# The first expert stage of a two-layer gated kernel: biases by a bf16 one-hot product on TensorE, two transpositions in one bank with one copy

## The chip, the cores and the metric

One core of one Trainium2 chip runs the whole program. The metric is the device time of one execution in microseconds; lower is better. Engines are named as in the profile: PE is TensorE, PEld its weight loads, DVE VectorE, ACT ScalarE, POOL GpSimd, SP the engine that issues most DMAs.

## The reference

The program computes two layers over 64 sequences of 64 tokens of width 256. Each layer is a mixer (attention among heads in the first, a scan over time in the second) and a feed-forward part, each added to the residual through a tanh gate. The part that is changed here is the feed-forward part of the first layer, 16 experts of which each token uses 6:

```python
def expert_step(y, params):
    W1, B1, W2, B2, W3, B3, c = params
    h = jax.nn.silu(xf @ W1.T + B1) * (xf @ W3.T + B3)
    out = h @ W2.T + B2
    return (y + c[:, None] * out, None)
```

W1 and W3 are 176 x 256, W2 is 256 x 176, c is the token's weight for the expert (zero where it isn't chosen). The second layer has 64 experts of width 96 without biases, 8 for each token.

## The kernel before, in words

The engines run lists of instructions of their own and meet at semaphores. Stages follow one another: A and B (projections and attention), G0 (routing of the first layer and its shared expert), H0 (its experts), M (scan of the second layer and its routing), H1 (its experts), I1 (the last sums).

**G0** goes over eight groups of 512 tokens. For a group, TensorE computes logits, ranks and the shared expert; VectorE normalises the rows (`normalised_rows`), chooses the experts, gives every choice a slot, and gates the shared expert's hidden rows (`shared_gated`, L1827); POOL sends each token's row to its slots with one indirect DMA for each choice (L779). VectorE's list for group g also holds work for groups g+1 to g+3, so that TensorE's products for one group stand beside VectorE's work for others. At the end VectorE works out which expert each tile of slots belongs to and which groups a tile needs. SP loads the expert weights and, at L586, the biases of all experts, the same row for all 128 partitions (`w_bias`).

**H0** goes over 208 tiles of 128 slots, all of one expert each, in a software pipeline written out step by step. In step j the engines do:

- TensorE: `tr(j)` two transpositions of the tile's rows (L1037, bank j%2); `turn(j-3)` two transpositions of the hidden values (L1052, banks 4 and 5); `up(j-1)` the product with W1 and W3, two f32 products of 352 columns (L1044, banks 2 and 3); `down(j-4)` two f32 products of 256 columns (L1061, banks 6 and 7), the bias B2 through a row of ones.
- ScalarE: a copy of each pair of transpositions to SBUF (L1330 `h_xT`, L1345 `h_hT`), the silu (L1340), and the result scaled by c (L1363).
- VectorE: `hidden(j-1)` adds the biases to the up product (L1912, from the bank and `w_bias` to `h_gu`), waits for the silu of the first half, multiplies (L1920); between the two it adds results of tokens whose choices are all in (`first_add_token`). For every fourth tile it also picks the weights c and the destinations.
- POOL: one indirect DMA for each tile sends the results to their tokens (L795). SP: loads four tiles of rows at a time into a ring of six slots (L648). ScalarE issues the loads of finished tokens (`token_in`, L1353), 28 of them.

Semaphores of the stage start with counts of 2 (or 8 for `y_done`), so that the first steps pass their waits. H1 is the same loop for the second layer, without biases; the code of the two stages is shared through functions `experts(L)`, with `L0` and `L1`.

Of the kernel before, what the change touches and what calls it, by code (L numbers as in the profile page):

```python
# [13 lines left out]
P = 128  # L14
# [57 lines left out]
def flamingo(nc, x, ctxT, gates, wqkvT, bqkv, woT, bo, gate0T, gate0b, exp0, exp0b, sh1T, sh3T, sh2T, shb, bs2,  # L72
# [10 lines left out]
    with ctx:  # L83
# [109 lines left out]
        with ExitStack() as st:  # L193
# [6 lines left out]
            h_xT = s_("h_xT", [P, 2, KC, P])  # L200
            h_sg = s_("h_sg", [P, 2, L0.H])
            h_h = s_("h_h", [P, 2, L0.H])
            h_hT = s_("h_hT", [P, 2, L0.NC, P])
            with ExitStack() as st1:
                s1 = sb_in(st1)
                s_b = s1("s_b", [P, CHOICES // 2 * D])
                s_x = s1("s_x", [P, 2, D])
                if nc.sbuf_base < g1_end:
                    s1("gap1", [P, (g1_end - nc.sbuf_base) // 4])
                w1_base = nc.sbuf_base  # L210
                w_all1 = s1("w_all1", [P, L1.E * L1.W])
                in_front = (nc.sbuf_top - big - w1_base) // (L1.W * 4)
            h_gu = s_("h_gu", [P, 2, 2 * L0.H])
# [7 lines left out]
            w_bias = s_("w_bias", [P, L0.E * 2 * L0.H])  # L221
# [246 lines left out]
        def _(sp):  # L468
# [107 lines left out]

            for s in range(2):
                sp.wait_ge(o_st[s], 16 * (NG // 2 + 1))
# [7 lines left out]
            load(w_bias[:], exp0b.partition_broadcast(P))  # L586
# [120 lines left out]
        n_load = {"A": 3, "H0": 4}  # L707
# [4 lines left out]
        def _(pool):  # L712
# [73 lines left out]
            def experts(L):  # L786

                q = lay[L.name]

                def body(b):  # L790
                    for s in range(TD):
                        i = TD * b + s
                        pool.wait_ge(q["y_done"], i + YB + 1)
                        pool.sem_inc(spacer, 1)
                        pool.indirect_dma_start(  # L795
                            y_d[L.name], bass.IndirectOffsetOnAxis(ap=h_ix[:, i % IX:i % IX + 1], axis=0),
                            result_buffer(L, i), None).then_inc(result_stored(L, i), 16)

                for b in range(0, L.tiles // TD):
                    body(b)  # L800
# [15 lines left out]
        def _(pe):  # L816

            for L in (L0, L1):
                for name in ("t_done", "u_done", "ht_done", "d_done"):
                    pe.sem_inc(lay[L.name][name], 2)  # L820
# [277 lines left out]
            experts(L0, w_all0)  # L1098
# [79 lines left out]
        def _(act):  # L1178
# [3 lines left out]
            for L in (L0, L1):  # L1182
                act.sem_inc(lay[L.name]["t_ready"], 2)
                act.sem_inc(lay[L.name]["ht_ready"], 2)
            act.sem_inc(lay["a"]["y_done"], YB)
# [136 lines left out]
            def experts(L):  # L1322
# [10 lines left out]
                def gate(i, s):  # L1333
                    if L.bias:
                        act.wait_ge(q["b_done"], i + 1)
                    else:
                        act.wait_ge(q["u_done"], i + 3)
                    act.wait_ge(q["h_done"], i + 1)
                    src = h_gu[:, s % 2, 0:L.H] if L.bias else ps[:, 2 + s % 2, 0:L.H]
                    act.activation(h_sg[:, s % 2, 0:L.H], src, ACT.Silu).then_inc(q["s_done"], 1)  # L1340

                def turn(i, s):
# [3 lines left out]
                             ps[0:h1, 4 + s % 2, 0:L.NC * P]).then_inc(q["ht_ready"], 1)  # L1346

# [8 lines left out]
                first_tokens = {step: t for t, step in sum_at["a"].items()} if L is L0 else {}  # L1356

                def result(i):
                    s = i % TD
                    result_free(act, L, i)  # L1360
                    act.wait_ge(q["ix_ready"], i // HB + 1)
                    act.wait_ge(q["d_done"], i + 3)
                    act.activation(result_buffer(L, i), ps[:, 6 + s % 2, 0:D], ACT.Copy,  # L1363
                                   scale=h_sum[:, s // HB, s % HB, 0:1]).then_inc(q["y_done"], 1)

                def body(b, first):
                    for s in range(TD):
                        j = TD * b + s
                        tr(j, s)
                        if not (first and s < 3):  # L1370
                            turn(j - 3, (s - 3) % TD)
                        if not (first and s < 1):
                            gate(j - 1, (s - 1) % TD)
                        if L is L0 and j >= 4:
                            result(j - 4)
                        if j in first_tokens:
                            token_in(first_tokens[j])

                act.preload_act_table(ACT.Silu)
                for b in range(L.tiles // TD):  # L1380
                    body(b, b == 0)
                n = L.tiles
                turn(n - 3, (n - 3) % TD)
                gate(n - 1, (n - 1) % TD)
                if L is L0:
                    result(n - 4)
                turn(n - 2, (n - 2) % TD)
                if L is L0:
                    result(n - 3)
                turn(n - 1, (n - 1) % TD)  # L1390
                if L is L0:
                    for i in range(n - 2, n):
                        result(i)

            experts(L0)
# [103 lines left out]
        def _(dve):  # L1499
            dve.sem_inc(sh_h, 2)  # L1500
            dve.sem_inc(lay["b"]["y_done"], YB)
            for L in (L0, L1):
                dve.sem_inc(lay[L.name]["h_done"], 2)
# [337 lines left out]

            no_rows_yet(L0)
# [18 lines left out]
            for g in range(NG):  # L1861
# [11 lines left out]
                if g + 3 < NG:  # L1873
                    normalised_rows(L0, g + 3)
            groups_needed(L0)
# [3 lines left out]
            def experts(L):  # L1879
# [18 lines left out]
                def place_of(m, nth):  # L1898
                    dve.drain()
                    if L is L0 and nth >= NB:  # L1900
                        dve.wait_ge(q["y_done"], YB + HB * (nth - 1))
# [7 lines left out]
                def hidden(i, s, e):  # L1909
                    if L.bias:  # L1910
                        dve.wait_ge(q["u_done"], i + 3)
                        dve.tensor_tensor(h_gu[:, s % 2, :], ps[:, 2 + s % 2, 0:2 * L.H],  # L1912
                                          w_bias[:, bass.ds(e * 2 * L.H, 2 * L.H)], ALU.add).then_inc(q["b_done"], 1)
                        for t, part in adds_at.get(i, []):
                            first_add_token(t, part)
                        dve.drain()
                    src = h_gu[:, s % 2, L.H:2 * L.H] if L.bias else ps[:, 2 + s % 2, L.H:2 * L.H]
                    dve.wait_ge(q["ht_done"], i + 1)
                    dve.wait_ge(q["s_done"], i + 1)
                    dve.tensor_tensor(h_h[:, s % 2, 0:L.H], src, h_sg[:, s % 2, 0:L.H], ALU.mult)\  # L1920
# [57 lines left out]
                last = [None] * 4  # L1978

                def body(b, first):  # L1980
                    known = last + [None] * TD
                    for s in range(TD):
                        j = TD * b + s
                        if not (first and s < 1):
                            hidden(j - 1, (s - 1) % TD, known[s + 3])
                        if L.bias and s % 4 == 0:
                            known[s + 4:s + 8] = four_experts(dve, L, TD // 4 * b + s // 4)
# [11 lines left out]
                    last[:] = known[TD:]  # L1999
# [7 lines left out]
                hidden(n - 1, (n - 1) % TD, last[3])  # L2007
# [11 lines left out]
            dve.memset(h_hT[:], 1.0)  # L2019
            dve.wait_ge(in_sem, 16 * n_load["H0"])  # L2020
# [205 lines left out]
```

## Time and profile before

| | us |
|---|---|
| median of 2 runs | 2034.15 (2031.23 to 2037.07) |
| span of the profiled execution | 2033.8 |
| PE busy in it | 1667.8 (82%) |
| PEld | 1230.8 (61%) |
| DVE | 1143.7 (56%) |
| ACT | 793.7 (39%) |
| POOL | 1035.7 (51%) |
| H0 in it, first transposition to last result | 554.7 to 1078.0 |

No time beside its span is given for the profiled execution. Busy shares are averages over stages that have different limits; a stage's own limit is read from that stage's stretch. The clock that a stretch was granted is given as a share of 2.4 GHz (0.50 is 1.2 GHz).

### The profile page before, as it was taken

The numbers are of one execution on the slowest core, as the hardware profiler recorded it, in microseconds if no ns is written. First come the engines' busy times: TensorE is split into PE (matmuls) and PEld (weight loads), VectorE is DVE, ScalarE is ACT, GpSimd is POOL, SyncE is SP. The second block draws the span as 40 slices with busy tenths as digits, with TensorE's granted clock in tenths as the row PEclk, the third lists the DMA queues.
The fourth block names the chain that finished last, engine by engine and source line by source line (L and its number), as shares of the span: only waits on it lengthen the run. The fifth ranks groups of instructions, "written<-read, shape, count | busy, mean of one in ns | idle before, by whom it ended". The sixth has DMA issues, their size and how long they took to land. (4 is left out here: it accounts for less than half of the span.)

```text
span 2033.8 us, 36331 instructions
## 1 busy us (share of the span) xinstructions
PE 1667.8 (82%) x9306; PEld 1230.8 (61%) x9306; DVE 1143.7 (56%) x3507; ACT 793.7 (39%) x2194; POOL 1035.7 (51%) x1023
## 2 busy tenths in 40 slices
PE   7988986888699999999996556654169999999992
PEld 3465664555377777777773223332159988887882
DVE  3132345665544566666665656677435577777764
ACT  3411222222145545454454334432135554554441
POOL 5040006577753333333331265777777666666652
PEclk9999997998899999999997778766579999999996
DMA  9836647993476778778433136333956678888874
GB/s 302 261 106 157 159 124 253 347 344 111 154 280 226 270 270 289 274 285 279 156 133 113 62 119 249 127 131 119 385 189 204 196 256 277 279 279 279 279 256 166
DMA packets 244105, 444.72 MB, mean 219 GB/s; under 512 B 92560, under 2 KB 174608, under 8 KB 241168
## 3 DMA queue, kind: packets, MB, share of 16 engines
q1 hardware_dynamic: 168352, 237.46, 36.6%
q0 software_dynamic: 47856, 147.81, 20.0%
q10 hardware_dynamic: 27712, 57.28, 8.4%
q8 instruction: 79, 1.29, 0.3%
q14 instruction: 106, 0.87, 0.1%
HBM read 281.09 MB, written 237.60 MB: 255 GB/s over the span
## 5 line engine op out<-in xcount | busy, mean ns | idle before, releaser
L1044 PE MATMUL ps<-w_all,h_xT 128*128 x2112 | 550.1, 384 | 0.3 <-ACT h_xT L1330 0.3
L1061 PE MATMUL ps<-w_all,h_hT 89*128 (+1 forms) x1472 | 411.7, 384 | 20.4 <-DVE h_y L1927 18.4
L795 POOL DMA_INDIRECT y_b<-h_y,h_ix x314 | 316.7, 1009 | 165.2 <-issue 111.5
L1044 PEld LDWEIGHTS ps<-w_all,h_xT 128*128 128x128 f32 x2112 | 347.1, 193 | 47.9 <-issue 3.8
L795 POOL DMA_INDIRECT y_a<-h_y,h_ix x208 | 202.2, 972 | 301.8 <-ACT h_y L1363 290.1
L779 POOL DMA_INDIRECT xs_b<-h_x,slot_of x256 | 260.7, 1018 | 169.6 <-DVE slot_of L1758 92.5
L1061 PEld LDWEIGHTS ps<-w_all,h_hT 89*128 89x128 f32 (+1 forms) x1472 | 270.9, 192 | 84.4 <-issue 28.8
L1330 ACT COPY h_xT<-ps 128x256 f32<-128x256 f32 x528 | 194.5, 368 | 191.6 <-PE ps L1037 188.6
L779 POOL DMA_INDIRECT xs_a<-h_x,slot_of x192 | 192.2, 1001 | 119.1 <-issue 57.6
L1037 PE MATMUL ps<-ident,h_x 128*128 128x128 f32 x912 | 177.6, 276 | 30.6 <-DMA h_x<-xs_b 30.4
L1037 PEld LDWEIGHTS ps<-ident,h_x 128*128 128x128 f32 x912 | 128.1, 142 | 84.1 <-issue 20.2
L1912 DVE TENSOR_TENSOR h_gu<-ps,w_bias 128x352 f32<-128x352 f32 x208 | 109.2, 525 | 121.2 <-PE ps L1044 115.3
L1052 PE MATMUL ps<-ident,h_h 128*88 128x128 f32 (+1 forms) x736 | 167.5, 274 | 8.6 <-DVE h_h L1920 8.6
L1340 ACT ACTIVATE h_sg<-h_gu 128x176 f32<-128x176 f32 x208 | 72.8, 350 | 258.7 <-DVE h_gu L1912 258.7
L1345 ACT COPY h_hT<-ps 96x128 f32<-96x128 f32 (+1 forms) x528 | 161.9, 307 | 9.3 <-PE ps L1052 9.3
L1927 DVE TENSOR_SCALAR h_y<-ps,h_sum 128x256 f32<-128x256 f32 x314 | 149.4, 476 | 24.8 <-DMA y_b<-h_y,h_ix 20.3
L1920 DVE TENSOR_TENSOR h_h<-ps,h_sg 128x96 f32<-128x96 f32 x320 | 81.7, 255 | 95.9 <-ACT h_sg L1340 91.8
L978 PE MATMUL ps<-h_y,e_w 128*128 128x512 f32 (+1 forms) x192 | 99.2, 672 | 33.3 <-DVE e_h L1827 33.3
L1340 ACT ACTIVATE h_sg<-ps 128x96 f32<-128x96 f32 x320 | 80.0, 250 | 83.6 <-PE ps L1044 82.8
L1920 DVE TENSOR_TENSOR h_h<-h_gu,h_sg 128x176 f32<-128x176 f32 x208 | 71.2, 342 | 57.3 <-PE ps L1052 21.7
L1363 ACT ACTIVATE h_y<-ps,h_sum 128x256 f32<-128x256 f32 x208 | 95.0, 457 | 1.4 <-PE ps L1061 1.3
L1052 PEld LDWEIGHTS ps<-ident,h_h 128*88 128x88 f32 (+1 forms) x736 | 88.0, 123 | 12.0 <-DVE h_h L1920 11.3
(266 smaller groups left out, 2238.5 us busy)
## 6 DMA issues: line engine op xcount, KB each, us to landing
xs_b<-void_d SPq DMA_DIRECT2D x40, 1128.0 KB
h_x<-xs_b SPq DMA_DIRECT2D x80, 564.0 KB
h_c<-y_a ACTq DMA_DIRECT2D x28, 768.0 KB, 5.4
h_x<-xs_a SPq DMA_DIRECT2D x34, 564.0 KB, 4.4
xs_a<-void_d ACTq DMA_DIRECT2D x16, 1128.0 KB, 14.0
w_all<-in_exp SPq DMA_DIRECT2D x6, 2560.0 KB, 21.6
h_x<-y_b SPq DMA_DIRECT2D x28, 512.0 KB
s_b<-y_b SPq DMA_DIRECT2D x28, 512.0 KB
```

Of the source, the lines that this page charges most:

```text
L779: pool.indirect_dma_start(xs_d[L.name], bass.IndirectOffsetOnAxis(ap=slot_of[:, g * GT + j, k:k + 1], axis=0), h_x[:, g % NB, j, :], None) ...
L795: pool.indirect_dma_start(y_d[L.name], bass.IndirectOffsetOnAxis(ap=h_ix[:, i % IX:i % IX + 1], axis=0), result_buffer(L, i), None).then_i ...
L1037: m = pe.transpose(ps[:, s % 2, c * P:(c + 1) * P], rows[:, s % HB, c * P:(c + 1) * P], ident[:])
L1044: m = pe.matmul(ps[:, 2 + s % 2, 0:2 * L.H], h_xT[:, s % 2, c, :], w_all[:, bass.ds(e * L.W + c * 2 * L.H, 2 * L.H)], start=(c == 0), stop ...
L1052: m = pe.transpose(ps[0:h1, 4 + s % 2, j * P:(j + 1) * P], h_h[:, s % 2, j * h1:(j + 1) * h1], ident[:])
L1061: m = pe.matmul(ps[:, 6 + s % 2, 0:D], h_hT[0:w, s % 2, j, :], w_all[0:w, bass.ds(e * L.W + L.up0 + j * D, D)], start=(j == 0), stop=(j == ...
L1330: act.copy(h_xT[:, s % 2].rearrange("p c n -> p (c n)"), ps[:, s % 2, 0:D])\
L1340: act.activation(h_sg[:, s % 2, 0:L.H], src, ACT.Silu).then_inc(q["s_done"], 1)
L1345: act.copy(h_hT[0:h1, s % 2, 0:L.NC, :].rearrange("p j n -> p (j n)"), ps[0:h1, 4 + s % 2, 0:L.NC * P]).then_inc(q["ht_ready"], 1)
L1912: dve.tensor_tensor(h_gu[:, s % 2, :], ps[:, 2 + s % 2, 0:2 * L.H], w_bias[:, bass.ds(e * 2 * L.H, 2 * L.H)], ALU.add).then_inc(q["b_done" ...
L1920: dve.tensor_tensor(h_h[:, s % 2, 0:L.H], src, h_sg[:, s % 2, 0:L.H], ALU.mult)\
L1927: dve.tensor_scalar(result_buffer(L, i), ps[:, 6 + s % 2, 0:D], h_sum[:, s // HB, s % HB, 0:1], None, ALU.mult)\
```

## The change

All of it concerns the first expert stage (`L0`). The biases of an expert become a third product into the up product's accumulator: its weights are `b_sel`, for each expert a 128x128 matrix with ones in rows e, 32+e and 64+e; its moving operand is `b_row`, 128 rows of 352 bf16, of which rows 0 to 15, 32 to 47 and 64 to 79 hold the f32 biases of the 16 experts split into three bf16 parts. `bias_rows` builds both on VectorE in G0, after the list for group 4; SP loads the biases three times into 16 partitions each (`b_f`) at the start of G0, in place of the broadcast. The silu and the multiplication now read the accumulator.

The transpositions of tile j and of the hidden values of tile j-3 go to the two halves of one bank, and one ScalarE copy (128x512) takes both to `h_pair`. The row of ones for B2 is now a column of `h_h0`, so that it comes with the transposition (89 columns in the first half). The initial counts of the stage's semaphores go. The list of TensorE for a step stays in its order.

```diff
+            h_pair = s_("h_pair", [P, 2, 2 * D])
+            h_h0 = s_("h_h0", [P, 2, L0.NC, L0.MH + 1])
...
-            w_bias = s_("w_bias", [P, L0.E * 2 * L0.H])
+            b_sel = s_("b_sel", [P, L0.E, P], BF16)
+            b_row = s_("b_row", [P, 2 * L0.H], BF16)
+            b_f = s_("b_f", [P, 2, 2 * L0.H])
+            b_h = s_("b_h", [P, 2 * L0.H], BF16)
...
+            for k in range(3):
+                load(b_f[32 * k:32 * k + L0.E, 0, :], exp0b.rearrange("(e n) -> e n", e=L0.E))
...
-            load(w_bias[:], exp0b.partition_broadcast(P))
...
-        n_load = {"A": 3, "H0": 4}
+        n_load = {"A": 3, "G0": 6}
...
+            def first_experts():
...
+                def turn(i):
+                    pe.wait_ge(q["h_done"], i + 1)
+                    for k in range(L0.NC):
+                        w = h1 + (1 if k == 0 else 0)
+                        m = pe.transpose(ps[0:w, (i + 3) % 2, D + k * P:D + (k + 1) * P], h_h0[:, i % 2, k, 0:w], ident[:])
+                    m.then_inc(q["ht_done"], 1)
+                def up(i, e):
+                    pe.wait_ge(q["t_ready"], i + 1)
+                    out_ = ps[:, 2 + i % 2, 0:2 * L0.H]
+                    pe.matmul(out_, b_sel[:].rearrange("p e n -> p (e n)")[:, bass.ds(e * P, P)], b_row[:],
+                              start=True, stop=False)
+                    for c in range(KC):
+                        m = pe.matmul(out_, h_pair[:, i % 2, c * P:(c + 1) * P],
+                                      w_all0[:, bass.ds(e * L0.W + c * 2 * L0.H, 2 * L0.H)],
+                                      start=False, stop=(c == KC - 1))
+                    m.then_inc(q["u_done"], 1)
+                def down(i, e):
+                    if i >= 2:
+                        pe.wait_ge(q["y_done"], i - 1)
...
+                for j in range(L0.tiles + 4):
+                    if j < L0.tiles:
+                        tr(j)
+                    if 0 <= j - 3 < L0.tiles:
+                        turn(j - 3)
+                    if 0 <= j - 1 < L0.tiles:
+                        up(j - 1, known[j - 1])
...
+                    if j >= 4:
+                        down(j - 4, known[j - 4])
...
+                def pair(j):
+                    if j < L0.tiles:
+                        act.wait_ge(q["t_done"], j + 1)
+                    if j >= 3:
+                        act.wait_ge(q["ht_done"], j - 2)
+                    if j >= 5:
+                        act.wait_ge(q["d_done"], j - 4)
+                    elif j >= 2:
+                        act.wait_ge(q["u_done"], j - 1)
+                    act.copy(h_pair[:, j % 2, :], ps[:, j % 2, :]).then_inc(q["t_ready"], 1)
+                def gate(i):
+                    act.wait_ge(q["u_done"], i + 1)
+                    if i >= 2:
+                        act.wait_ge(q["h_done"], i - 1)
+                    act.activation(h_sg[:, i % 2, :], ps[:, 2 + i % 2, 0:L0.H], ACT.Silu).then_inc(q["s_done"], 1)
...
+            def bias_rows():
+                dve.wait_ge(in_sem, 16 * n_load["G0"])
+                dve.memset(b_row[:], 0.0)
+                dve.tensor_tensor(b_f[:, 1, 0:L0.E], ident[:, 0:L0.E], ident[:, 32:32 + L0.E], ALU.add)
+                dve.drain()
+                dve.tensor_tensor(b_f[:, 1, 0:L0.E], b_f[:, 1, 0:L0.E], ident[:, 64:64 + L0.E], ALU.add)
+                dve.drain()
+                dve.tensor_copy(b_sel[:], b_f[:, 1, 0:L0.E].unsqueeze(2).to_broadcast([P, L0.E, P]))
+                dve.drain()
+                for k in range(3):
+                    part = slice(32 * k, 32 * k + L0.E)
+                    for i in range(k):
+                        dve.tensor_copy(b_h[part], b_f[part, 0, :])
+                        dve.drain()
+                        dve.tensor_tensor(b_f[part, 0, :], b_f[part, 0, :], b_h[part], ALU.subtract)
+                        dve.drain()
+                    dve.tensor_copy(b_row[part], b_f[part, 0, :])
+                dve.drain()
...
                 if g + 3 < NG:
                     normalised_rows(L0, g + 3)
+                if g == 4:
+                    bias_rows()
...
-                def hidden(i, s, e):
-                    if L.bias:
-                        dve.wait_ge(q["u_done"], i + 3)
-                        dve.tensor_tensor(h_gu[:, s % 2, :], ps[:, 2 + s % 2, 0:2 * L.H],
-                                          w_bias[:, bass.ds(e * 2 * L.H, 2 * L.H)], ALU.add).then_inc(q["b_done"], 1)
+                def hidden(i, s):
+                    if L is L0:
+                        dve.wait_ge(q["s_done"], i + 1)
+                        if i >= 2:
+                            dve.wait_ge(q["ht_done"], i - 1)
+                        dve.tensor_tensor(h_h0[:, i % 2, :, 0:L.MH],
+                                          ps[:, 2 + i % 2, L.H:2 * L.H].rearrange("p (k n) -> p k n", k=L.NC),
+                                          h_sg[:, i % 2, :].rearrange("p (k n) -> p k n", k=L.NC), ALU.mult)\
+                           .then_inc(q["h_done"], 1)
                         for t, part in adds_at.get(i, []):
                             first_add_token(t, part)
```

## Rows read from the trace of the kernel before

**Rows 1.** Table by stretches: length, busy PE, PEld, DVE, ACT, POOL, clock, DMA, GB/s.

```profile
650.00:700.00 50.00, 50.00 (x242) 38.30 (x241) 23.88 (x66) 24.91 (x80) 19.38 (x21) 1.00 0.74 258
...
900.00:950.00 50.00, 50.00 (x242) 38.26 (x242) 30.07 (x80) 25.05 (x81) 19.39 (x20) 1.00 0.79 279
```

**Rows 2.** Timeline of one step of H0, TensorE: start, duration, engine, line, operation.

```profile
802.20 0.39 PE L1037 MATMUL ps<-ident,h_e 128*128 128x128 f32 x2
...
802.42 0.38 PE L1052 MATMUL ps<-ident,h_h 128*88 128x128 f32 x2
...
802.64 1.35 PE L1044 MATMUL ps<-w_all,h_xT 128*128 x4
...
803.82 1.03 PE L1061 MATMUL ps<-w_all,h_hT 89*128 x4
...
804.69 0.38 PE L1037 MATMUL ps<-ident,h_e 128*128 128x128 f32 x2
```

**Rows 3.** Groups by shape, 560 to 1073 us: count, busy, mean ns, idle.

```profile
L1912 DVE TENSOR_TENSOR h_gu<-ps,w_bias 128x352 f32<-128x352 f32 x207 | 108.7, 525 | 121.2 <-PE ps L1044 115.3 <-issue 4.2
...
L1363 ACT ACTIVATE h_y<-ps,h_sum 128x256 f32<-128x256 f32 x204 | 93.1, 457 | 0.1
...
L1345 ACT COPY h_hT<-ps 88x256 f32<-88x256 f32 x205 | 76.3, 372 | 0.0
...
L1330 ACT COPY h_xT<-ps 128x256 f32<-128x256 f32 x206 | 74.7, 363 | 2.6 <-issue 2.2 <-DMA y_a<-h_y,h_ix 0.5
```

**Rows 4.** Timeline of G0's last third and of H0's start, VectorE and TensorE.

```profile
487.38 1.38 DVE L1643 TENSOR_SCALAR h_x<-x_res,mean,rstd 128x256 f32<-128x256 f32 x4
...
488.68 1.40 DVE L1827 SCALAR_TENSOR_TENSOR e_h<-ps,e_b,e_sg 128x512 f32<-128x512 f32 x2
...
489.48 6.60 PE L978 MATMUL ps<-h_y,e_w 128*96 128x512 f32 x8 [5.34 <-DVE e_h L1827]
...
554.68 0.69 PE L1037 MATMUL ps<-ident,h_e 128*128 128x128 f32 x2 [2.91 <-DVEq L442]
```

**Rows 5.** Groups by shape of TensorE, 0 to 600 us: two bf16 products.

```profile
L959 PE MATMUL ps<-r_m,ones_h 128*128 128x16 bf16 x48 | 2.8, 170 | 0.0
...
L967 PE MATMUL ps<-r_acc_h,ones_h 16*128 16x208 bf16 x1 | 0.3, 347 | 9.1 <-DVE r_acc_h L1785 9.1
```

**Rows 6.** Table by stretches, around the product of 208 columns.

```profile
551.00:560.00 9.00, 5.16 (x12) 2.85 (x13) 3.88 (x13) 1.97 (x3) 6.88 (x7) 0.50 1.07 383
```

**Rows 7.** Timeline of that stretch, TensorE: two transpositions.

```profile
555.54 0.68 PE L1037 MATMUL ps<-ident,h_e 128*128 128x128 f32 x2 [0.17 <-issue]
```

**Rows 8.** Groups by shape of VectorE and of ScalarE, whole span.

```profile
L1690 DVE CAST r_m<-r_hot 128x64 bf16<-128x64 f32 x8 | 1.7, 207 | 0.6
...
L1785 DVE CAST r_acc_h<-r_acc 128x320 bf16<-128x320 f32 x1 | 0.5, 498 | 0.1
...
L2019 DVE MEMSET h_hT<- 128x512 f32 x1 | 0.5, 485 | 0.3 <-DVEq L442 0.3
...
L1785 DVE CAST r_acc_h<-r_acc 128x208 bf16<-128x208 f32 x1 | 0.3, 269 | 0.1
...
L1274 ACT COPY h_y<-ps 128x512 f32<-128x512 f32 x32 | 17.2, 589 | 26.1 <-PE ps L938 25.9
```

**Rows 9.** Timeline of G0, VectorE: short operations, alone and after drains.

```profile
485.85 0.55 DVE L1688 TENSOR_TENSOR hot4p<-hot,r_p 128x384 f32<-128x384 f32 x1
...
521.92 0.17 DVE L1739 TENSOR_TENSOR r_dg<-r_end,ident 128x16 f32<-128x16 f32 x1
...
552.26 0.27 DVE L1789 TENSOR_SCALAR r_fl<-r_fl 128x208 f32<-128x208 f32 x1
...
552.60 0.27 DVE L1791 TENSOR_SCALAR r_fl<-r_fl 128x208 f32<-128x208 f32 x1
```

**Rows 10.** DMA issues: engine, count, KB each, us to landing.

```profile
h_c<-y_a ACTq DMA_DIRECT2D x28, 768.0 KB, 5.4
...
w_bias<-in_exp0b SPq DMA_DIRECT2D x1, 2816.0 KB, 40.7
```

## What the change was predicted to do, before it ran

> **What bounds the kernel now.** I read the table by stretches first. Stage H0 (the first expert stage, 208 tiles, 554.7 to about 1078 us) has TensorE busy for 50.00 of 50 us at a granted clock of 1.00, while VectorE works 23.9 to 30.1 and ScalarE 25 of the same 50 us [rows 1]. The reader is to see that the change takes work from the two engines that have time and gives some to the one that has none.
>
> "Busy" can hide gaps, so I then read one step in order of time [rows 2]. From 802.20 to 804.69 us, 2.49 us, TensorE starts: two transpositions of a tile's rows (L1037), two of the hidden values (L1052), four records of the up product (two f32 products of 352 columns, each in two records), four of the down product (256 columns). Start to start: 0.44 us for the four transpositions, 1.18 for up (0.295 a record), 0.87 for down (0.217 a record): together 2.49. No row carries an idle time, and the time goes with the columns: 0.295/352 and 0.217/256 are both 0.84 ns a column. 208 steps of 2.49 are 518 us, which is the stage. So a step is a sum of columns, and no wait is in it that another product could fill.
>
> Third, the groups of the same stage [rows 3]: the bias addition costs VectorE 525 ns a tile, ScalarE copies each transposition for 363 and 372 ns and scales the result for 457. VectorE's waits there end on TensorE (115 of 121 us). They pace nothing.
>
> Last, the stage before, G0, in which the change puts a new piece on VectorE. VectorE goes without a pause from the normalised rows of group 7 (487.38) into the gated rows of group 5 (488.68), and TensorE, idle for 5.34 us, is released by just those at 489.48 [rows 4]. H0's first transposition, at 554.68, is released by the end of VectorE's list [rows 4]. There VectorE is the path.
>
> **The change, part by part.**
>
> *Bias product, added, 208 times on TensorE.* One bf16 product of 352 columns opens each up group. Before has no bf16 product of that length. The nearest is that of 208 columns, 347 ns in one record [rows 5], in a stretch at clock 0.50 (1.2 GHz) [rows 6]; one of 16 columns takes 170 [rows 5], nearly all of it fixed. (347 - 170)/208 is 0.85 ns a column at half clock; 352 columns at full clock then take 0.85 x 352/2 = 150 ns, half an f32 record of that length. Upper bound: all 347 ns are columns, 294 ns, the f32 record's own 0.295 [rows 2]. Lower bound: the fixed part is longer at half clock. Two transpositions last 0.68 us there [rows 7] and 0.39 at full clock [rows 2], start to start 0.11; with their columns at twice that, 0.68 - 4 x 0.11 = 0.24 is fixed, and 347 - 240 leaves 0.51 ns a column, 90 ns. I take 150, since the same columns pass in one record, not two: 208 x 0.150 = **31.2 us** (bounds 18.7 to 61.2). Nothing hides it: the cover would be idle TensorE, of which a step has about 0.01 us.
>
> The Trainium skill ("TensorE: Matmul & The Clock Gate", Back-to-back issue gap) gives 216 ns for an isolated bf16 product of 512 columns but 131 in a sustained stream; by the first 352 columns are an estimated 149 ns and the sum stays, by the second they are under 131 and the sum loses at least 4 us. It is the cheap-product rival below.
>
> *Loading the one-hot weights* happens behind the last transposition (0.11 us), and the load of the next f32 weights behind the 0.15 us of the bias product. The transpositions, one weight load each, start every 0.11 us [rows 2], so a full f32 load fits: nothing. If it didn't, 0.11 a step, 23 us, as in the dear-product rival.
>
> *bias_rows, added once on VectorE in G0,* between the two groups of [rows 4]: one memset of 352 (0.33, from 485 ns for 512 [rows 8]), two additions of 16 columns (0.17 each [rows 9]), a cast to 2048 bf16, six casts and three subtractions of 352, ten drains. Casts: 207 ns for 64, 269 for 208 in this stage, but 498 for 320 in a later one [rows 8]. By the first two 352 columns are 0.33 and 2048 are 1.06; by the first and the last 0.53 and 2.46. Subtractions: 0.53, from 0.55 for 384 [rows 9]. A drain: operations of 0.27 start 0.34 apart [rows 9], 0.08 each. Low: 0.33 + 0.34 + 1.06 + 2.0 + 1.6 + 0.8 = 6.1; high: 0.33 + 0.34 + 2.46 + 3.2 + 1.6 + 0.8 = 8.7. I take **6.8**, nearer the rows of the same stage. Queued behind it are the gated rows of group 5, on which TensorE waits already, and all later groups: it comes out in full at H0's start. The rows are loaded at G0's start, five groups ahead, so its wait for them is nothing.
>
> The Trainium skill ("VectorE: DVE Perf Modes", the perf-mode tier table) lets an f32 copy within SBUF run at two elements a cycle, 1227 ns for 2048. The 269 ns row agrees, the 498 one does not; by it the piece is near its low end.
>
> *Copies.* Two copies of 363 and 372 ns [rows 3] become one of 128x512, whose row is 589 [rows 8]. It starts after a step's last transposition (0.6 us into it), ends at 1.2, and is wanted when the next step's up begins, 0.44 into that: about 1.9 us of slack. ScalarE's step falls from some 1.54 to 1.40 us. VectorE loses 0.53 us a tile. Neither moves TensorE: nothing, as long as its columns fill the step. If a wait did come through, it would be the ScalarE rival's price.
>
> *Moved.* The broadcast of the biases (2816 KB, 40.7 us to land [rows 10], issued at 409.8) goes; three small loads are issued on SP at G0's start, ahead of loads that wait for TensorE anyway. No engine's idle time before ends on it: nothing. SP's reload of a row slot waits, its two initial counts gone, for two more tiles, 5 us of the 60 that six slots of four tiles hold: nothing. The stage's last chain loses the 0.53 addition and gains 0.2 in the copy: -0.3 once.
>
> **Sum.** Span 2033.8, the only time the profiled execution has here; the runs' median, 2034.15, is 0.35 above. 31.2 + 6.8 - 0.3 = 37.7, so 2071.5 for that span, **2072 us** for a median: slower by 1.85%.
>
> **Rivals.**
> - *Cheap product:* it streams at its lower bound, 90 to 130 ns: 18.7 to 27 us, so 2059 to 2068. For: only one long bf16 row stands in the trace. Against: its most direct reading is 150.
> - *VectorE's piece is covered:* G0 ends as before, 2034.15 + 31 = 2065. For: VectorE has idle stretches between groups. Against: the piece stands where TensorE already waits for VectorE, and H0's first product still waits for the end of VectorE's list [rows 4].
> - *Dear product:* a full 0.295 us record, or its weight load exposed (0.11): 2034.15 + 54 to 61 + 6.5 = 2095 to 2102. For: the 347 ns allow it. Against: the fixed part would have to be zero.
> - *ScalarE becomes late:* in 28 of the steps [rows 10] it issues a token load, and waits first until VectorE has added an earlier token, which now comes after the gating. At 1 us each beyond the slack, 28 us: 2100; at a few tenths, 2080. Against: 1.9 us of slack.
> - *Not slower:* the step is a chain of waits with columns inside, so the product fills idle time and the missing addition shortens the chain. That decides once TensorE idles over 0.15 us a step. With the product free the time is 2034 + 6.5 = 2041; if the chain itself loses up to 0.5 us a step, as low as 1930. Against: 0.01 us of idle.
>
> **How the numbers follow.** Forecast 0.62 (its own range 2067 to 2078: the bounds of VectorE's piece, and the 0.15% by which single runs stand off their median); cheap product 0.06; covered piece 0.08; dear product 0.12; ScalarE late 0.07; not slower 0.05, of it 0.04 faster by over 2%. 2% is about what a measurement of this kernel can tell from no change: 40.7 us, so slower begins at 2074.8, within the forecast's upper part. A quarter of the forecast (0.155), the dear product and the late ScalarE give slower 0.35; same 0.61. The range 2062 to 2084 holds the forecast, the covered piece, most of the cheap product and the mild end of the late ScalarE, 0.8 together.
>
> **What would show it.** Right: in H0 a step of 2.64 us with TensorE still busy throughout, the bias records 0.15 us ahead of the next start, the f32 records at 0.295 and 0.217 as before; a one-time gap before the group-5 gated rows longer by 6 to 8 us; H0 starting near 561.5 and lasting some 31 us longer; everything behind it shifted by a constant. Wrong: steps under 2.6 or idle TensorE rows released by the 589 ns copy; an H0 start at 555; or a stage M or H1 of another length, which nothing here prepares for.

## The result, and the profile after

| | before | after |
|---|---|---|
| median of 2 runs, us | 2034.15 | 2068.13 (2066.27 to 2069.99) |
| span of the profiled execution | 2033.8 | 2068.3 |
| H0's first transposition | 554.68 | 561.46 |
| H0, first transposition to last result | 523.33 | 553.80 |
| from there to M's last table of tiles | 383.95 | 382.53 |
| from there to H1's last result | 536.62 | 534.79 |
| last sums | 35.23 | 35.69 |

The ratio is 1.0164 [1.0122, 1.0207]: slower by 1.6%, within the range given and 4 us under the time given. The five lines below the spans come from the starts and ends of single rows in the two traces; their differences add up to the 34.5 us between the spans.

First the busy times of the whole execution, from the page of the changed kernel:

```profile
PE 1699.6 (82%) x9514; PEld 1261.2 (61%) x9514; DVE 1034.4 (50%) x3312; ACT 809.8 (39%) x1989; POOL 1035.7 (50%) x1023
```

VectorE has lost 109 us of work and TensorE has gained 32. The table by stretches of H0 (columns as in [rows 1]) shows which of the two counts:

```profile
650.00:700.00 50.00, 50.00 (x248) 38.71 (x247) 9.92 (x38) 24.74 (x57) 18.47 (x19) 1.00 0.68 238
900.00:950.00 50.00, 50.00 (x248) 38.72 (x247) 19.93 (x61) 24.99 (x57) 18.35 (x20) 1.00 0.77 268
```

TensorE is busy for 50.00 of 50 us at a granted clock of 1.00, as before; VectorE's column has fallen, from 23.88 and 30.07, and the other engines' columns have moved by one at most. One step of TensorE in the changed kernel, in order of time, answers to [rows 2]:

```profile
802.62 0.38 PE L1112 MATMUL ps<-ident,h_x 128*128 128x128 f32 x2
802.84 0.38 PE L1120 MATMUL ps<-ident,h_h 128*89 128x128 f32 x2
803.06 0.31 PE L1126 MATMUL ps<-b_row,b_sel 128*128 128x352 bf16 x1
803.21 1.35 PE L1129 MATMUL ps<-w_all,h_pair 128*128 x4
804.39 1.03 PE L1139 MATMUL ps<-w_all,h_pair 89*128 x4
805.26 0.38 PE L1112 MATMUL ps<-ident,h_x 128*128 128x128 f32 x2
```

The reader is to compare starts, not durations: the bias product's row says 0.31, but the next product starts 0.15 after it. Up still takes 1.18 and down 0.87, start to start. The step is 2.64 us against 2.49, no row has an idle time, and 208 steps account for the longer stage. The groups of the same stage by shape (columns as in [rows 3]) say the rest:

```profile
L1435 ACT COPY h_pair<-ps 128x512 f32<-128x512 f32 x207 | 121.4, 586 | 5.2 <-DMA y_a<-h_y,h_ix 4.1 <-issue 0.7 <-PE ps L1120 0.3
L2010 DVE TENSOR_TENSOR h_h<-ps,h_sg 128x176 f32<-128x176 f32 x207 | 70.9, 342 | 341.5 <-ACT h_sg L1441 341.5
L1126 PE MATMUL ps<-b_row,b_sel 128*128 128x352 bf16 x207 | 64.9, 313 | 0.0
L1126 PEld LDWEIGHTS ps<-b_row,b_sel 128*128 x206 | 20.1, 97 | 0.0
```

The single copy takes 586 ns for the 735 of two. The load of the one-hot weights takes 97 ns, and the bias product behind it has no idle time: it is hidden.

G0's last third, VectorE and TensorE, answers to [rows 4]; some of the rows between are left out:

```profile
488.24 1.38 DVE L1717 TENSOR_SCALAR h_x<-x_res,mean,rstd 128x256 f32<-128x256 f32 x4
489.60 0.20 DVE L1919 MEMSET b_row<- 128x176 uint32 x1
...
490.16 1.23 DVE L1924 CAST b_sel<-b_f 128x2048 bf16<-128x2048 f32 x1
491.46 0.33 DVE L1933 CAST b_row<-b_f 16x352 bf16<-16x352 f32 x1
...
492.26 0.52 DVE L1931 TENSOR_TENSOR b_f<-b_f,b_h 16x352 f32<-16x352 f32 x1
...
495.61 1.41 DVE L1901 SCALAR_TENSOR_TENSOR e_h<-ps,e_b,e_sg 128x512 f32<-128x512 f32 x2
...
496.41 2.02 PE L982 MATMUL ps<-h_y,e_w 128*96 128x512 f32 x2 [11.47 <-DVE e_h L1901]
...
561.46 0.69 PE L1112 MATMUL ps<-ident,h_e 128*128 128x128 f32 x2 [2.91 <-DVEq L446]
```

`bias_rows` lasts from 489.60 to 495.61, 6.0 us, and TensorE's wait for the gated rows behind it grows from 5.34 to 11.47: paid in full there. H0 starts 6.78 us later; the other 0.8 was already there in G0's earlier rows.

### The profile page after: what moved, and what is told of

Its sections match the earlier page's. It is cut to its first block and busy times, and to the rows that moved or that the text cites. A ratio compares the mean times of both kernels' runs of the same rounds, so it can differ in the third digit from the quotient of the medians.

```text
span 2068.3 us, 35207 instructions
## 1 busy us (share of the span) xinstructions
PE 1699.6 (82%) x9514; PEld 1261.2 (61%) x9514; DVE 1034.4 (50%) x3312; ACT 809.8 (39%) x1989; POOL 1035.7 (50%) x1023
## 5 line engine op out<-in xcount | busy, mean ns | idle before, releaser
L1129 PE MATMUL ps<-w_all,h_pair 128*128 x832 | 281.9, 461 | 0.0
L1048 PE MATMUL ps<-w_all,h_xT 128*128 x1280 | 267.8, 332 | 0.0
L1065 PE MATMUL ps<-w_all,h_hT 96*128 x640 | 197.8, 391 | 20.6 <-DVE h_y L2026 18.3
L1139 PE MATMUL ps<-w_all,h_pair 89*128 (+1 forms) x832 | 214.5, 379 | 0.0
L1048 PEld LDWEIGHTS ps<-w_all,h_xT 128*128 128x128 f32 x1280 | 204.1, 193 | 3.2 <-issue 2.4
L1390 ACT COPY h_xT<-ps 128x256 f32<-128x256 f32 x320 | 119.3, 373 | 186.6 <-PE ps L1041 186.2
L1139 PEld LDWEIGHTS ps<-w_all,h_pair 89*128 89x128 f32 (+1 forms) x832 | 157.8, 190 | 55.4 <-issue 0.5
L1129 PEld LDWEIGHTS ps<-w_all,h_pair 128*128 128x128 f32 x832 | 150.5, 191 | 47.0 <-issue 1.0
L1065 PEld LDWEIGHTS ps<-w_all,h_hT 96*128 96x128 f32 x640 | 113.2, 194 | 30.0 <-issue 29.1
L1435 ACT COPY h_pair<-ps 128x512 f32<-128x512 f32 x211 | 123.6, 586 | 5.3 <-DMA y_a<-h_y,h_ix 4.1
```

The costliest lines, as they stand in the source:

```text
L1048: m = pe.matmul(ps[:, 2 + s % 2, 0:2 * L.H], h_xT[:, s % 2, c, :], w_all[:, bass.ds(e * L.W + c * 2 * L.H, 2 * L.H)], start=(c == 0), stop ...
L1065: m = pe.matmul(ps[:, 6 + s % 2, 0:D], h_hT[0:w, s % 2, j, :], w_all[0:w, bass.ds(e * L.W + L.up0 + j * D, D)], start=(j == 0), stop=(j == ...
L1129: m = pe.matmul(out_, h_pair[:, i % 2, c * P:(c + 1) * P], w_all0[:, bass.ds(e * L0.W + c * 2 * L0.H, 2 * L0.H)], start=False, stop=(c == ...
L1139: m = pe.matmul(ps[:, 4 + i % 2, 0:D], h_pair[0:w, (i + 3) % 2, D + k * P:D + (k + 1) * P], w_all0[0:w, bass.ds(e * L0.W + L0.up0 + k * D, ...
L1390: act.copy(h_xT[:, s % 2].rearrange("p c n -> p (c n)"), ps[:, s % 2, 0:D])\
L1435: act.copy(h_pair[:, j % 2, :], ps[:, j % 2, :]).then_inc(q["t_ready"], 1)
```

## The experiments

Each kernel was timed beside the kernel before on the same chip, whose medians were 2035.79 (19 runs, beside E1, E2, E4 and E5), 2037.63 (13, beside E3 and E6 to E8), 2037.77 (7, beside E9 and E10) and 2035.69 us (23, beside E11 and E12).

**E1: the changed kernel without the product.** B1 and B3 are missing from its result.

```diff
-                    pe.matmul(out_, b_sel[:].rearrange("p e n -> p (e n)")[:, bass.ds(e * P, P)], b_row[:],
-                              start=True, stop=False)
...
-                                      start=False, stop=(c == KC - 1))
+                                      start=(c == 0), stop=(c == KC - 1))
```

> The changed kernel without its bias product: TensorE's first product of each up group is gone, all else stays (bias_rows too), so the biases B1 and B3 are left out of what is computed. Theory (H0 is a sum of TensorE's columns): the step falls from 2.64 to 2.49 us, H0 from 553.8 to 523 us, H0 still starts at 561.5, time 2068 - 31 = 2037 us. Rival (part of the change's cost is in the new copy, the 89-column transposition or the new waits, and the product is partly hidden): H0 stays over 528 us, the time over 2042.

Measured 2035.39 us, 1.000 [0.9989, 1.001]. H0 lasts 523.37 us and its step in the timeline is 2.49 again:

```profile
801.70 1.35 PE L1127 MATMUL ps<-w_all,h_pair 128*128 x4
802.88 1.03 PE L1137 MATMUL ps<-w_all,h_pair 89*128 x4
803.75 0.38 PE L1112 MATMUL ps<-ident,h_e 128*128 128x128 f32 x2
803.97 0.38 PE L1120 MATMUL ps<-ident,h_h 128*89 128x128 f32 x2
804.19 1.35 PE L1127 MATMUL ps<-w_all,h_pair 128*128 x4
```

The 30.4 us of H0 are the product and nothing else of the change. But H0 still starts late, at 560.92, and the whole is no slower than before. Some 4 to 6 us less must be spent behind H0 (its last result comes 6.3 and 3.9 us later than in the two profiles of the kernel before); E6, E8, E11 and E12 are about that.

**E2: the product twice.** The biases are counted twice.

```diff
+                    pe.matmul(out_, b_sel[:].rearrange("p e n -> p (e n)")[:, bass.ds(e * P, P)], b_row[:],
+                              start=False, stop=False)
```

> The changed kernel with the bias product issued twice in each up group (the second adds to the first, so the biases count double). Theory (each product costs its own columns, 150 ns): step 2.79 us, H0 553.8 + 31 = 585 us, time 2068 + 31 = 2099 us. Rival (in a row of bf16 products one costs less than its columns, under 131 ns): H0 under 581 us, time under 2095. Rival (the first product only fills a gap at the change of type, so the second costs more or less than the first): H0 differs from 585 by over 6 us either way.

Measured 2096.32 us, 1.0291 [1.0264, 1.0318]. H0 lasts 584.79 us, 30.99 more than with one product: 149 ns each. The timeline shows both products at the same spacing:

```profile
803.48 0.31 PE L1126 MATMUL ps<-b_row,b_sel 128*128 128x352 bf16 x1
803.63 0.31 PE L1128 MATMUL ps<-b_row,b_sel 128*128 128x352 bf16 x1
803.78 1.35 PE L1131 MATMUL ps<-w_all,h_pair 128*128 x4
```

So the price is the product's own and not that of a change between kinds of product: the second bf16 product, behind another one, costs what the first does. The Trainium skill ("TensorE: Matmul & The Clock Gate", Back-to-back issue gap) has both figures of the prediction: its isolated spacing, by which 352 columns are an estimated 149 ns, agrees with the 149 ns of this run. Its sustained figure, 131 ns for 512 columns and so by estimate under 131 for 352, came out nowhere in this stream.

**E3: `bias_rows` moved** to where VectorE waits, before group 4's third piece of gated rows.

```diff
                 for q in range(3):
+                    if g == 4 and q == 2:
+                        bias_rows()
                     shared_gated(g, q)
...
-                if g == 4:
-                    bias_rows()
```

> The changed kernel with bias_rows moved ahead on VectorE's list: in group 4 between the second and the third gated rows of the shared expert, where VectorE waited 6.2 to 6.8 us for ScalarE's silu. Theory (in G0 the piece costs its 6.0 us because it stands where TensorE waits for VectorE): H0 starts at 555 to 556 instead of 561.5, TensorE's 11.5 us wait falls back to 5.5, time 6 us under the changed kernel, 2062. Rival (the shift of H0's start doesn't reach the end, because stages behind take it up): H0 starts 6 us earlier and the time stays within 2 us of the changed kernel's. Rival (the piece delays the group wherever it stands): H0 still starts at 561.

Measured 2062.54 us, 1.0121 [1.0104, 1.0138], against 2068.40 for the changed kernel on the same chip (E8). VectorE's timeline:

```profile
459.34 1.40 DVE L1901 SCALAR_TENSOR_TENSOR e_h<-ps,e_b,e_sg 128x512 f32<-128x512 f32 x2
460.72 0.20 DVE L1919 MEMSET b_row<- 128x176 uint32 x1
...
466.30 0.34 DVE L1933 CAST b_row<-b_f 16x352 bf16<-16x352 f32 x1
467.56 0.75 DVE L1901 SCALAR_TENSOR_TENSOR e_h<-ps,e_b,e_sg 96x512 f32<-96x512 f32 x1 [0.93 <-ACT e_sg L1347]
```

The kernel before has an idle stretch in that place, as its timeline shows:

```profile
458.45 1.40 DVE L1827 SCALAR_TENSOR_TENSOR e_h<-ps,e_b,e_sg 128x512 f32<-128x512 f32 x2
466.36 0.75 DVE L1827 SCALAR_TENSOR_TENSOR e_h<-ps,e_b,e_sg 96x512 f32<-96x512 f32 x1 [6.51 <-ACT e_sg L1287]
```

There VectorE waits 6.51 us for ScalarE. The 6 us of `bias_rows` fit into it with 0.93 to spare, H0 starts at 555.37, and 5.9 us are saved. H0 itself stays at 553.69. Against the kernel before, this run costs 24.9 us by medians, although its H0 starts on time and is 30.2 to 30.4 us longer: some 5 us come back here too, with no late start of H0.

**E4: the shared bank and copy alone**, on the kernel before; VectorE adds the biases as it did.

```diff
+                    act.copy(h_pair[:, j % 2, :], ps[:, j % 2, :]).then_inc(q["t_ready"], 1)
...
-                    act.copy(h_xT[:, s % 2].rearrange("p c n -> p (c n)"), ps[:, s % 2, 0:D])\
-                       .then_inc(q["t_ready"], 1)
...
```

> The second part of the change alone: both transpositions of a step in one bank with one ScalarE copy, but the biases added by VectorE from the broadcast rows as before, no bias product, no bias_rows. Theory (copies pace nothing): step 2.49 us, H0 523 us from 554.7, time 2034 us, within 3. Rival (the shared copy makes TensorE wait, or removes a wait): H0 off 523 by over 4 us, the time outside 2030 to 2038.

Measured 2033.31 us, 0.9986 [0.9974, 0.9998]. H0 starts at 554.39 and lasts 523.49: the copy paces nothing there. Whether the 2.5 us of the whole belong to it isn't told by H0.

**E5: the product and `bias_rows` alone**, with two copies as before.

```diff
+                    if L.bias:
+                        pe.matmul(ps[:, 2 + s % 2, 0:2 * L.H],
+                                  b_sel[:].rearrange("p e n -> p (e n)")[:, bass.ds(e * P, P)], b_row[:],
+                                  start=True, stop=False)
...
```

> The first part of the change alone: the bias product and bias_rows, but two banks and two ScalarE copies as before. Theory: the whole cost is here, step 2.64 us, H0 554 us from 561, time 2068 us. Rival (the shared copy hides or adds part of the cost): H0 off 554 by over 4 us, the time outside 2064 to 2072.

Measured 2064.6 us, 1.0134 [1.0115, 1.0153]; H0 starts at 560.79 and lasts 553.46. E4 and E5 divide the change: all that H0 and its start lose is in the product and its rows.

**E6 and E8: the kernels before and after, unchanged,** for a second profile and more runs of each.

> The kernel before, unchanged, profiled a second time. Theory (the length of the second expert stage H1 differs by several us from execution to execution with its small waits, whatever the kernel): ratio 1.000 within 0.2%, H0 523.3 us from 554.7 again, but H1's length, 536.6 us in the first profile, off by up to 9 us. Rival (the changed kernels really give back 5 us in H1): H1 within 2 us of 536.6.

> The changed kernel, unchanged, timed in more rounds. Theory: 31.0 us in H0 and 6.8 in G0 against the kernel before, together 37 us, so ratio 1.018 (2072 us beside 2035). Rival (part is given back behind H0, as the first pair of profiles and the run without the product suggest): 30 to 33 us, ratio 1.0145 to 1.0165, with H1 some 3 to 8 us shorter than in profiles of the kernel before.

E6 measured 2036.19, 0.9996 [0.9984, 1.0008]; E8 2068.40, 1.015 [1.0127, 1.0173], which is 30.8 us. The second profiles repeat the first: H0 lasts 523.49 and 553.79; from H0's end to H1's last result the kernel before takes 920.6 and 921.4 us and the changed one 917.3 and 916.9. The theory that the first profile of before was odd, and the whole 37 us would show, missed: 3 to 5 us come back, in M and in H1. E8's rival had the time right (30 to 33 us); of the 3 to 8 us by which it had H1 shorter, 1.8 are there in the first pair of profiles and 2.7 in the second.

In M the place can be seen. The first residual (L2102 before, L2194 after) starts 39.3 and 39.5 us behind H0's last result in the kernel before, and 36.6 in both profiles of the changed one. Timeline of TensorE in M's first products, before:

```profile
1089.40 1.91 PE L1115 MATMUL ps<-w_o,minus 128*128 128x512 f32 x2
1091.10 1.84 PE L1114 MATMUL ps<-w_k,ident 128*128 128x512 f32 x2
1092.78 1.02 PE L1115 MATMUL ps<-w_o,minus 128*128 128x512 f32 x2
```

and after:

```profile
1124.48 2.04 PE L1176 MATMUL ps<-w_o,ident 128*128 128x512 f32 x2 [2.58 <-DVE w_o L2148]
1126.32 1.80 PE L1177 MATMUL ps<-w_o,minus 128*128 128x512 f32 x2
1127.95 1.02 PE L1176 MATMUL ps<-w_k,ident 128*128 128x512 f32 x2
```

The same pairs take 1.8 to 2.0 us at the lower level of the granted clock (1.2 GHz) and 1.02 at the higher (2.4 GHz). The rise comes 14.8 us behind H0's end before and 12.7 after. Over the profiles of all twelve experiments and the first two, the first stretch at the lower level behind H0 lasts 13.7 us with the residual at 39.2 to 40.2, or 10.2 us with the residual at 36.4 to 37.2, and nothing else. In the first case the granted clock falls 0.9 to 1.9 us behind H0's last result, in the second 2.0 to 3.0. That is an association; no run changed when the clock falls and nothing else.

**E7: the kernel before with the next group's first gated pair issued early.** What the two kernels share is TensorE's wait of some 5 us a group for gated rows in G0 [rows 4], 33.3 us in seven waits in the kernel before. VectorE's list issues that pair right behind the addition of the group before:

```diff
-                    shared_gated(g, q)
+                    if g == 0 or q:
+                        shared_gated(g, q)
...
                 shared_added(g)
+                if g + 1 < NG:
+                    shared_gated(g + 1, 0)
```

> The kernel before with one piece of VectorE's list in G0 moved: the first gated rows of group g+1 come right after the shared expert's sum of group g, ahead of the choice of experts and of the normalised rows. Theory (TensorE's 3 to 7 us wait per group in G0 is for the order of VectorE's list): the waits of 5.3 us before the third up product go, H0 starts 15 to 30 us earlier than 554.7, time 2005 to 2020 us. Rival (VectorE's list is full, so TensorE waits as long one product later, for the normalised rows): H0 starts within 5 us of 554.7, time within 6 us of before.

Measured 2016.48 us (2011.36 to 2021.50), 0.9905 [0.9875, 0.9935]: 1% under the kernel before. H0 starts at 531.06, 23.6 us earlier, but lasts 531.41, 8 us longer. ScalarE and POOL show why, in the timeline:

```profile
573.36 0.97 POOL L779 DMA_INDIRECT xs_a<-h_x,slot_of  x1 [0.30 <-issue]
576.74 0.97 POOL L795 DMA_INDIRECT y_a<-h_y,h_ix  x1 [2.42 <-DMA xs_a<-h_x,slot_of]
...
581.08 0.47 ACT L1363 ACTIVATE h_y<-ps,h_sum 128x256 f32<-128x256 f32 x1 [6.56 <-DMA y_a<-h_y,h_ix]
...
586.53 0.47 ACT L1363 ACTIVATE h_y<-ps,h_sum 128x256 f32<-128x256 f32 x1 [4.20 <-DMA y_a<-h_y,h_ix]
```

POOL still sends G0's rows to their slots, from 499 to 574 us one DMA in about 1.27 us without a pause, and comes to H0's first result at 576.74, little sooner than before (578.82). TensorE now runs ahead of it until the result buffers are full: ScalarE waits 6.56 and 4.20 us for results to leave, and TensorE 5.4 for ScalarE's copy. In that pause TensorE's granted clock falls to 1.2 GHz, for 6.8 us; in the kernel before it stays at 2.4 GHz in that place. The table by stretches (columns as in [rows 1]) shows the granted clock:

```profile
575.00:585.00 10.00, 4.94 (x16) 3.21 (x16) 1.50 (x5) 1.25 (x4) 6.43 (x7) 0.79 0.79 266
585.00:595.00 10.00, 9.91 (x43) 7.25 (x43) 3.55 (x9) 4.71 (x16) 7.56 (x9) 0.87 1.13 450
```

TensorE's timeline shows the step behind the pause:

```profile
582.24 2.71 PE L1044 MATMUL ps<-w_all,h_xT 128*128 x4 [5.06 <-ACT h_xT L1330]
584.74 1.91 PE L1061 MATMUL ps<-w_all,h_hT 89*128 x4
```

Up takes 2.50 us there, start to start, instead of 1.18, and the next up starts at 587.60, a step of 5.36 us instead of 2.49. The wait of 5.06 and these 2.87 us are the 8. By these rows POOL's list is the next limit; no run shortened it.

**E9: E7's order with E4's shared copy.**

> The shared bank and copy of the change without its bias product (the biases are added by VectorE as before), and the first gated pair of each group issued right behind the addition of its first expert's results, as in e7. Theory: the shared copy paces nothing, so the time is that of e7, 2011 to 2021 us, with the first transposition of the first half of the last stage near 531 us. If the single copy frees VectorE where TensorE waited 5.1 us in e7, that half is 523 to 527 us long and the time comes down to 2008 to 2014 us. Rival: with the early pair the copy on ScalarE becomes the late one and that half is over 535 us long, time over 2022 us.

Measured 2016.53 us (2011.82 to 2021.72), 0.989 [0.9869, 0.9911]. H0 (the half that the expectation speaks of) starts at 532.30 and lasts 536.53. The time is E7's; the rival's longer half came, but not from the copy's own length. ScalarE's timeline:

```profile
575.38 0.35 ACT L1436 ACTIVATE h_sg<-h_gu 128x176 f32<-128x176 f32 x1 [1.22 <-DVE h_gu L1984]
584.70 0.47 ACT L1442 ACTIVATE h_y<-ps,h_sum 128x256 f32<-128x256 f32 x1 [8.97 <-DMA y_a<-h_y,h_ix]
585.07 0.58 ACT L1430 COPY h_pair<-ps 128x512 f32<-128x512 f32 x1
```

The copy waits in ScalarE's list behind a result, and the result for a DMA that POOL issues. TensorE waits 9.3 us for the copy, and its clock is at the lower level for 13.7 us from within that pause on.

**E10: the changed kernel with E3's place for `bias_rows` and E7's order.**

> The changed kernel with bias_rows moved as in e3 and the first gated pair of each group issued early as in e7. Theory: the product costs its 208 x 0.149 us wherever the half starts, so this half is about 31 us longer than e9's and the time is 28 to 33 us over e9's, some 2042 to 2049 us. Rival: what the half lost to waits in e7 (531 us against 523) is time in which the product fits, so the half is 554 us long as in the changed kernel and the difference to e9 is 21 to 25 us, some 2034 to 2040 us.

Measured 2047.06 us, 1.0057 [1.0034, 1.008]: 30.5 over E9, as the theory has it. In the profiles H0 is 559.28 against 536.53, 22.7 longer, as the rival has it, and against E7's 531.41 it is 27.9. The pauses in H0 differ too: in E10 TensorE waits 4.7 us for the copy, with 3.4 us at the lower clock. And E7 and E9 scatter over 10 us from run to run, as much as is in dispute: inconclusive, except that the product costs most of its price there too.

**E11: a delay alone**, idle work for VectorE in the kernel before, at the place of `bias_rows`.

```diff
+                if g == 4:
+                    for _ in range(13):
+                        dve.drain()
+                        dve.memset(hot4p[:], 0.0)
```

> The kernel before with 13 idle memsets of 128x384 (some 5 to 6.5 us with their drains) on VectorE in the place where the change has bias_rows, and nothing else. It asks whether a later start of the first expert stage alone brings time back behind that stage. Theory that it does (the first stretch of stage M at the lower clock depends on when it falls, and the second expert stage takes up some of the delay in its waits): the first expert stage starts some 6 us later and lasts 523.5 us as before, and the time is only 0 to 3 us over that of the kernel before. Rival, that the delay is paid in full and what came back behind has to do with VectorE's missing addition or the product: 5 to 7 us over the kernel before, with M's first residual 39 us and the second expert stage some 537 us long as before.

Measured 2038.05 us (12 runs), 1.0011 [0.9999, 1.0023]: 2.4 us over the kernel before. VectorE's timeline and H0's first transposition:

```profile
489.83 1.38 DVE L1643 TENSOR_SCALAR h_x<-x_res,mean,rstd 128x256 f32<-128x256 f32 x4
491.42 0.38 DVE L1878 MEMSET hot4p<- 128x384 f32 x1 [0.20 <-issue]
...
563.73 0.69 PE L1037 MATMUL ps<-ident,h_e 128*128 128x128 f32 x2 [2.84 <-DVEq L442]
```

TensorE's wait for the gated rows is 12.70 us, against 5.47 in E6, and H0 starts 6.8 us later than in E6. So of a delay of some 7 us 2.4, at most 4.7 by the interval, are seen at the end, with no product and no change in H0. It is not M's clock here: in this profile the first residual is at 39.4. The profiled run was the slowest of the twelve (2043.26), so its stages don't show where the time came back.

**E12: VectorE's addition left out** of the kernel before; B1 and B3 are missing. As in the changed kernel, the additions of finished tokens move behind the multiplication, and a drain goes.

```diff
-                        dve.tensor_tensor(h_gu[:, s % 2, :], ps[:, 2 + s % 2, 0:2 * L.H],
-                                          w_bias[:, bass.ds(e * 2 * L.H, 2 * L.H)], ALU.add).then_inc(q["b_done"], 1)
...
```

> The kernel before with VectorE's addition of B1 and B3 left out (the silu and the multiplication read the accumulator; those biases are missing from the result) and nothing else. It asks whether the relief of VectorE alone shortens anything. Theory that it does not, since TensorE's columns set the step and what came back in e1 came with the later start: the first expert stage starts as before and lasts 523 us, and the time is within 2 us of the kernel before. Rival, that the missing addition is what shortens the stages behind: 4 to 8 us under the kernel before, with the second expert stage at 528 to 532 us.

Measured 2033.54 us (12 runs), 0.9989 [0.9975, 1.0002]; H0 lasts 522.75, H1 533.49. The relief of VectorE is worth 0.6 us in H0; the 2.2 us of the whole have an interval that holds zero. The rival's 4 us or more stand near its far end (5.1): not excluded, but not shown.

## Why the prediction was right, and the step that missed

- *Bias product:* predicted 0.150 us in each step, measured 0.149 (E2) and 30.5 us in H0 where 31.2 less 0.3 was forecast. The cheap product (90 to 130 ns), the dear one (0.26 to 0.295) and the case in which the product fills idle time all fell with the 0.15 between the rows.
- *Loading the weights:* predicted nothing, and up keeps its 1.18 us.
- *`bias_rows`:* 6.8 was taken, 6.0 measured, just under the low end of 6.1. The large cast took 1.23 us where 1.06 to 2.46 stood in the bounds; casts of 352 took 0.33 and subtractions 0.52, as the rows of the same stage had it. The memset ran as 176 words in 0.20, not 0.33. The Trainium skill ("VectorE: DVE Perf Modes", the perf-mode tier table) has 1227 ns for a copy of 2048 f32 at two elements a cycle: the trace agrees, with 1.23 us.
- *Its place:* TensorE's wait grew by 6.1, and moving the piece into an idle stretch gave 5.9 back (E3). The covered-piece rival fell.
- *Copies, VectorE's relief, moved loads:* predicted nothing. H0 is within 0.2 us of the kernel before in E4 and 0.6 shorter in E12; in the changed kernel TensorE waits on the 586 ns copy once, for 0.5 us, at the start. ScalarE never became late.
- *"Everything behind it shifted by a constant":* this step failed. M came 1.4 us and H1 1.8 us shorter, the last sums 0.5 longer; an M or H1 of another length is what the prediction itself named as a sign of being wrong. By medians the change costs 34.0 and 30.8 us where 37.7 was the sum. H0 and its start account for 37.2 in the first pair of profiles and 35.3 in the second, so some 3 to 5 us came back. Of it 2.7 appear at M's first residual, with the shorter stretch at the lower clock, of which M later loses 1.3. The rest lies in H1, in small waits whose order differs from profile to profile. E11 shows that part of a delay can be missing at the end, but the delay isn't shown to be the cause. From H0's last result to the end of the program the kernel before takes 955.8 and 956.1 us, and no other profile reaches that: they take 945.2 (E2) to 954.3 (E11). E4, whose H0 starts and lasts as before, takes 947.9, in the fastest of its ten runs. By medians E4 and E12, which delay nothing, are 2.5 and 2.2 us under the kernel before, and E3, whose H0 starts on time, has its 5 us back. So what shortens the stages behind H0 stays open.

The forecast held because what came back is about a tenth of the sum and the range was wider than that. That H0 starts 6.78 us later, just as the 6.8 of the sum has it, is partly luck: 6.0 of it are `bias_rows`, and 0.8 stood in earlier rows of G0.

## What to carry to other kernels

Where a stage's limit is one engine that has no idle row, price added work on it by the start-to-start distance of the nearest rows, per column and per record, and count relief of the other engines as nothing. One-time work should go where its engine idles in the timeline: 6 us of preparation cost 6 us before a row on which another engine waited, and nothing in an idle stretch a little earlier in the list. And do not carry a delay through later stages as a constant: here 3 to 5 us of 35 to 37 didn't arrive at the end, and no run showed why.

## What was not expected of the hardware

- From H0's last result to M's first residual the same work took 36.4 to 37.2 us or 39.2 to 40.2, with the first stretch at 1.2 GHz of 10.2 or 13.7 us, fixed to neither kernel alone: E7 and E1 had the short one, E11 and E12 the long one.
- H1, the same instructions in every kernel, lasted 527.5 us (E2) to 537.3 (E6).
- A memset of 352 bf16 zeros was issued as 176 words of 32 bits and took 0.20 us.
- Duration rows mislead for products in a stream: 313 ns a record for the bias product, of which 149 cost time.
- A pause of TensorE inside H0 costs more than its own length: with waits of 5.4 us, and 6.8 us at 1.2 GHz from within them on, H0 is 8 us longer in E7; with 9.3 and 13.7 us it is 13 longer in E9.
